# Four-layer attention and expert network on one core: sixteen expert tiles of the second layer moved into the routed part of the last group

### Which function is being tuned?

```python
x = x + attention0(layernorm(x), ctx)         # layer 0: 16 heads, position bias
x = x + routed_ffn0(layernorm(x))             # 2 of 8 experts + a shared one
x = x + attention1(layernorm(x), ctx)         # per row, 16 x 16 heads
x = x + expert_ffn1(layernorm(x))             # the change acts here
x = x + attention2(...); x = x + quantized_ffn2(...)
x = x + attention3(...); x = x + expert_ffn3(layernorm(x))

def expert_ffn1(x):                           # 8 experts, 2 for each token, hidden 512
    probs = softmax(x @ router); w, idx = top_k(probs, 2); w = softmax(w)
    # for each token: sum over its 2 experts of w * (silu(x@gate_e) * (x@up_e)) @ down_e
```

### What does the change do?

When three of the four groups have made their lists, a first plan counts the full tiles of each expert's list (length shifted right by 7) and takes up to 16 of them. These 16 "early" tiles run at set places in the stretch after the last group: their products stand on TensorE between the routed steps, their silu and result copies on ScalarE, and their gates between the pieces on VectorE. They use banks 0 to 3 and weight buffers of their own, and the routed steps get banks 4 and 5 where they had 0 to 5. The routed steps are unrolled. The later plan leaves out what was taken, so the loop goes over 23 tiles. The zeros for the result list in HBM are written in thirds during the groups' turns, and not after the last one; the third phase's weights load after early tile 7 is issued.

```diff
+EARLY = 16
+LOOPS = {1: (MOE_TILES - EARLY) // 2, 3: MOE_TILES // 2}
+EARLY_AT = {"opening": [0, 1], "counted": [2], 0: [3], 1: [4], 2: [5, 6], 3: [7], "rest": [8, 9], "first": [10, 11],
+            "logits": [12], "lists": [13, 14, 15]}
...
+                def zero_results(at):
+                    sp.dma_start(yrows[at, :, :].rearrange("a p (r d) -> p (a r) d", d=D), rep(ZERO[:, 0:D], ZCHUNK)).then_inc(sem("results_zeroed"), 16)
...
+                    sp.wait_ge(sem("early_planned"), 1)
+                    filled(jf, GROUPS - 2, ("acc", "y", T - 1))
+                    for j in range(2):
+                        early_rows(j)
+                        early_up(j)
+                        early_down(j)
+                    for j in range(-1, EARLY - 2):
+                        if j + 3 < EARLY:
+                            filled(jg, 0, ("ex", j + 1))
+                            early_rows(j + 3)
+                            filled(jg, 0, ("eu", j + 1, h - 1))
+                            early_up(j + 3)
+                        if j >= 0:
+                            filled(jg, 0, ("acc", "ey", j))
+                            early_down(j + 2)
+                            early_store(j)
+                        if j == EARLY_AT[GROUPS - 1][-1]:
+                            load_third_phase()
+                    filled(jg, 0, ("eu", EARLY - 2, h - 1))
+                    sp.wait_ge(sem("tiles_planned"), 1)
+                    load_up(0, 0)
...
+            def early_up(j):
+
+                u, hc = j % 2, HIDS[1] // P
+                w = WUP["early"][u].rearrange("p (c n) -> p c n", c=KC)
+                pe.wait_ge(sem(f"rows_loaded{u}"), 16 * (j // 2 + 1))
+                ps, b = fill(jg, 0, ("ex", j))
+                for c in range(KC):
+                    last = pe.transpose(ps[:, c * P:(c + 1) * P], XS[:, u, c * P:(c + 1) * P], ident[:, :])
+                last.then_inc(bank_full[b], 1)
+                pe.wait_ge(sem(f"up_loaded{u}"), 16 * (j // 2 + 1))
+                ready(jg, 0, ("ex", j))
+                for s in range(hc // 2):
+                    ps, b = fill(jg, 0, ("eu", j, s))
...
+            def early_down(j):
+
+                u, hc = j % 2, HIDS[1] // P
+                w = WDN["early"][u].rearrange("p (c n) -> p c n", c=hc)
+                pe.wait_ge(sem(f"down_loaded{u}"), 16 * (j // 2 + 1))
+                ps, b = fill(jg, 0, ("acc", "ey", j))
+                for c in range(hc):
+                    if c % 2 == 0:
+                        ready(jg, 0, ("eu", j, c // 2))
+                    last = mm(ps[:, 0:D], HTE[:, u, c, :], w[:, c, :], c == 0, c == hc - 1)
+                last.then_inc(bank_full[b], 1)
+
+            def early_tiles(where):
+                for j in EARLY_AT[where]:
+                    if j + 1 < EARLY:
+                        early_up(j + 1)
+                    early_down(j)
...
+            early_up(0)
+            early_tiles("opening")
             routed_start()
-            with pe.Fori(0, GROUPS) as g:
+            early_tiles("counted")
+            for g in range(GROUPS):
                 routed(g)
+                early_tiles(g)
             routed_end()
-            layer1_logits(j2, 0, GROUPS - 1)
-            list_ranks(j2, 0, GROUPS - 1)
+            early_tiles("rest")
+            early_tiles("first")
+            layer1_logits(jg, 0, GROUPS - 1)
+            early_tiles("logits")
+            list_ranks(jg, 0, GROUPS - 1)
+            early_tiles("lists")
...
+            def early_silu(j):
+
+                u = j % 2
+                ps, b = full(jg, 0, ("ex", j))
+                act.activation(xsT[:, 2 + u, :, :], ps[:, 0:D].rearrange("p (c n) -> p c n", c=KC), ACT.Copy).then_inc(bank_empty[b], 1)
+                for s in range(HIDS[1] // P // 2):
+                    ps, b = full(jg, 0, ("eu", j, s))
+                    act.activation(SGE[:, b, :], ps[:, 0:256], ACT.Silu).then_inc(sem("silu_slots"), 1)
+
+            def early_result(j):
+
+                u = j % 2
+                ps, b = full(jg, 0, ("acc", "ey", j))
+                act.wait_ge(sem(f"y_stored{u}"), 16 * (j // 2 + PRIMED))
+                act.activation(YS[:, u, :], ps[:, 0:D], ACT.Copy).then_inc(bank_empty[b], 1)
...
+            def early_gates(j):
+
+                u = j % 2
+                for s in range(HIDS[1] // P // 2):
+                    ps, b = full(jg, 0, ("eu", j, s))
+                    dve.wait_ge(sem("silu_slots"), HIDS[1] // P // 2 * j + (s + 1))
+                    tt(HTE[:, u, 2 * s:2 * s + 2, :], ps[:, 256:512].rearrange("p (c n) -> p c n", c=2),
+                       SGE[:, b, :].rearrange("p (c n) -> p c n", c=2), ALU.mult).then_inc(bank_empty[b], 1)
...
+            def plan_early():
+
+                r = plan_row
+                full_tiles(False)
+                tile_starts()
+                d(tt(r(NEWROW), r(FIRSTROW), r(REGION0), ALU.subtract))
+                d(dve.tensor_scalar(r(TAKEN), r(FIRSTROW), -1.0, float(EARLY), ALU.mult, ALU.add))
+                settle()
...
+                J = MOE_TILES if rows else MOE_TILES - EARLY
...
                 for g in range(GROUPS):
                     routed_pairs(g)
-                    late.some(5)
+                    late.some(4)
                     for t in range(T):
                         routed_gate(g, t)
                         late.some(1)
                     if g == LAST_SHIFT:
                         late.until("shifted")
-                    late.some(2)
+                    late.some(1)
                     routed_sum(g)
-                late.some(5)
+                    for j in EARLY_AT[g]:
+                        early_gates(j)
+                        late.some(5 if j == EARLY_AT[2][0] else 0)
+                late.some(6)
                 routed_end()
+                for j in EARLY_AT["rest"]:
+                    early_gates(j)
+                    late.some(7)
...
+            def last_plan():
+
+                j = EARLY_AT["lists"]
+                early_gates(j[0])
+                plan_tiles(False)
+                early_gates(j[1])
+                prepare3()
+                early_gates(j[2])
```

More of the change, by code:

```diff
@@ L76 @@
 UNIT_RING = {"s": SCORE_RING, "p": PROB_RING, "o": PROB_RING}
+EARLY_RING = [0, 1, 2, 3]
+ROUTED_RING = [4, 5]
+GAP_RING = {"ex": EARLY_RING, "eu": EARLY_RING}
+GAP_RING.update({name: ROUTED_RING for name in ("cnt", "gt", "ow", "gu", "hs", "dn", "xT3", "lg1", "rk")})
+EARLY_AT = {"opening": [0, 1], "counted": [2], 0: [3], 1: [4], 2: [5, 6], 3: [7], "rest": [8, 9], "first": [10, 11],
+            "logits": [12], "lists": [13, 14, 15]}
 class BankPlan:
@@ L85, in __init__, with phase @@
         self.acc = 0
-    def phase(self, keys, turns, ring=None, side=()):
+    def phase(self, keys, turns, ring=None, side=(), rings=UNIT_RING):
         if ring is not None:
@@ L191, in build @@
     jf = bp.phase(k1f, GROUPS - 1)
[L192 to L195, removed]
+    gap_keys = [("cnt",), ("gt",)]
+    for g in range(GROUPS):
+        gap_keys += [("ow", g)] + [("gu", g, t) for t in range(T)] + [("hs", g)]
+    gap_keys += [("dn",)] + l1_keys
+    for j in range(EARLY):
+        gap_keys += [("ex", j)] + [("eu", j, c) for c in range(HIDS[1] // P // 2)] + [("acc", "ey", j)]
+    jg = bp.phase(gap_keys, 1, None, (), GAP_RING)
     def moe_steps(h, kind):
@@ L222, in moe_keys, with moe_plan @@
         return keys
[L224 to L228, removed]
+    def moe_plan(layer):
+        h = HIDS[layer] // P // 2
+        kinds = (("start", 1), ("loop", LOOPS[layer] - 1), ("end", 1))
         plans = {"first": ([], bp.phase([("xsT", 0)], 1))}
@@ L412, in build @@
         LORA_B = BIG[0:16, 3072 + D:3072 + 2 * D]
-        WB = [BIG[:, 6144 * u:6144 * (u + 1)] for u in range(2)]
+        WUP = {1: [BIG[:, 3072 * u:3072 * u + 2048] for u in range(2)], 3: [BIG[:, 6144 * u:6144 * u + 4096] for u in range(2)],
+               "early": [BIG[:, 6592:8640], BIG[:, 9664:11712]]}
+        WDN = {1: [BIG[:, 3072 * u + 2048:3072 * (u + 1)] for u in range(2)], 3: [BIG[:, 6144 * u + 4096:6144 * (u + 1)] for u in range(2)],
+               "early": [BIG[:, 8640:9664], XN[:, :, :].rearrange("p t n -> p (t n)")]}
         SG0 = BIG[:, 7168:8704].rearrange("p (b n) -> p b n", b=len(RING))
@@ L481, in build @@
         maski = AO[:, 1, P:2 * P].bitcast(I32)
-        R0 = lambda i, n=E: BIG[:, 10240 + TILES * E * i:10240 + TILES * E * i + TILES * n].rearrange("p (t e) -> p t e", t=TILES)
-        R0CMP = [BIG[:, 1024 * i:1024 * (i + 1)] for i in range(2)]
+        R0 = lambda i, n=E: BIG[:, 4224 + TILES * E * i:4224 + TILES * E * i + TILES * n].rearrange("p (t e) -> p t e", t=TILES)
+        R0CMP = [BIG[:, 2176 + 1024 * i:2176 + 1024 * (i + 1)] for i in range(2)]
         out_rows = out.rearrange("t p n -> (t p) n")
@@ L573, in ctx_loads @@
                 load_ctx2(slice(last * T, GROUPS * T))
+                zero_results(slice(0, 1))
```

(177 more changed lines are left out.)

167 lines of the change are left out of this document (94 added, 73 removed).

### What did one profiled run look like?

One profiled execution on the slowest core, in us unless ns is written; L12 is line 12 of the kernel. 1 busy time (PEld: TensorE's weight loads), 2 busy tenths in 40 slices (PEclk: granted clock), 3 DMA queues, 4 the chain that ended last, 5 costly groups with the idle time before them and its releaser, 6 DMA issues. The chain is left out here.

```text
span 1715.1 us, 26091 instructions
## 1 busy us (share of the span) xinstructions
PE 1327.7 (77%) x8177; PEld 1078.8 (63%) x8189; DVE 832.6 (49%) x2298; ACT 433.3 (25%) x1098; POOL 287.6 (17%) x306
## 2 busy tenths in 40 slices
PE   5877587685636248998988786877439999999997
PEld 3554444453423147888875565655329999999996
DVE  2258868778778731221233848485632222222222
ACT  2635245244112001111132232322101111111111
POOL 2010030020100020000023435351421111111111
PEclk9786686588777579999988898888759999999999
DMA  9992010010192258888820011100047888888884
GB/s 343 346 289 61 1 62 0 0 61 0 39 310 95 98 203 290 289 296 297 293 67 25 17 33 38 37 26 13 25 180 278 318 315 314 313 317 313 313 315 165
DMA packets 116307, 291.38 MB, mean 170 GB/s; under 512 B 8192, under 2 KB 90528, under 8 KB 101024
## 3 DMA queue, kind: packets, MB, share of 16 engines
q1 hardware_dynamic: 106032, 273.00, 45.5%
q0 software_dynamic: 10224, 17.77, 4.1%
HBM read 218.84 MB, written 71.90 MB: 170 GB/s over the span
## 5 line engine op out<-in xcount | busy, mean ns | idle before, releaser
L725 PE MATMUL bank<-norm_cols,work 128*128 128x128 f32 x3744 | 461.8, 277 | 20.8 <-DMA work<-in_moe 19.6
L725 PEld LDWEIGHTS bank<-norm_cols,work 128*128 128x128 f32 x3744 | 449.0, 193 | 38.8 <-issue 21.5
L1536 DVE TENSOR_TENSOR extra<-bank,span 128x256 f32<-128x256 f32 x234 | 99.2, 425 | 465.1 <-ACT span L1343 465.1
L725 PE MATMUL bank<-work,extra 128*128 128x256 f32 x936 | 240.0, 380 | 0.0
L1343 ACT ACTIVATE span<-bank 128x256 f32<-128x256 f32 x234 | 89.9, 384 | 541.9 <-PE bank L725 523.4
L725 PEld LDWEIGHTS bank<-work,extra 128*128 128x128 f32 x936 | 160.4, 191 | 12.5
L2634 POOL DMA_INDIRECT out_x<-att_rows,slot_token x39 | 60.7, 1556 | 378.0 <-ACT att_rows L1353 313.6
L2455 POOL TENSOR_TENSOR rstd<-var_eps,neg_half 128x4 f32<-128x4 f32 x17 | 17.3, 1018 | 501.6 <-DVE var_eps L1548 501.6
L725 PE MATMUL bank<-weights,norm_cols 128*128 128x512 f32 (+1 forms) x192 | 89.2, 614 | 12.2 <-ACT norm_cols L1374 5.5
L725 PE MATMUL bank<-work 128*128 128x256 f32 (+4 forms) x260 | 70.7, 418 | 28.0 <-ACT work L1374 12.7
L1280 ACT ACTIVATE work<-bank,row_max 128x128 f32<-128x128 f32 x256 | 69.8, 392 | 41.2 <-DVE row_max L1598 41.1
(11 more groups left out here) (330 smaller groups left out, 1965.6 us busy)
## 6 DMA issues: line engine op xcount, KB each, us to landing
work<-in_moe SPq DMA_DIRECT2D x78, 1024.0 KB, 7.5
work<-in_moe SPq DMA_DIRECT2D x39, 2048.0 KB, 7.8
work<-in_moe SPq DMA_DIRECT2D x39, 512.0 KB, 6.1
expert_rows_in<-zero SPq DMA_DIRECT2D x3, 5590.0 KB, 47.1
expert_rows_in<-zero SPq DMA_DIRECT2D x3, 5504.0 KB, 36.0
expert_rows_out<-zero SPq DMA_DIRECT2D x3, 5504.0 KB, 33.7
att_cols<-expert_rows_in SPq DMA_DIRECT2D x39, 130.0 KB, 2.0
att_cols<-expert_rows_in SPq DMA_DIRECT2D x39, 128.0 KB, 3.3
```

The source lines that it names most:

```text
L725: return pe.matmul(o, l, r, start=a, stop=z)
L1536: return dve.tensor_tensor(o, a, b, op)
```

### How fast was the old version?

| what | value |
|---|---|
| median of three runs | 1708.67 us |
| profiled execution, its own time | 1716.88 us |
| its span in the profile | 1715.1 us |
| TensorE matmul busy | 1327.7 us (77%) |
| VectorE busy | 832.6 us (49%) |
| ScalarE busy | 433.3 us (25%) |
| GpSimd busy | 287.6 us (17%) |
| all DMA | 291.38 MB, 170 GB/s over the span |

### What was predicted before the run?

The prediction took the loop as bound by TensorE and the stretch before it as paced by VectorE, with 93 us of TensorE idle. Its sum was 1708.7 - 101 + 37 = 1645 us, with a range of 1620 to 1676 us.

### Did it help?

Faster: a run takes 2.6% less time than it did.

The changed kernel takes 1665.38 us, the median of four runs (1660.63 to 1672.57), beside 1708.16 us for the kernel before (four runs in the same series). The ratio is 0.974, with a 95% interval of 0.971 to 0.978: 43 us or 2.5% faster by the medians, 20 us above the forecast point and inside its range.

A forecast was written before the change was run, and what follows sets the result against it.

The forecast's parts named there:

- the forecast was 101: Loop over the expert tiles: sixteen tiles fewer at 6.3 us each take 101 us off the path to the end.
- 15 to 20 us in which TensorE still waits: Stretch between last group and loop: TensorE still waits 15 to 20 us for a fixed order of pieces.
- the forecast of 185 us for the stretch: Stretch between last group and loop: grows from 148 us to about 185 us, 37 us longer.
- 110 us of tiles beside 55 us of old work: TensorE in the stretch: some 110 us of early tiles beside 55 us of old work, which gets a little shorter.
- The clock: TensorE in the stretch: busier, its granted clock should rise to an estimated 0.8 or 0.9, from 0.56, 0.72 and 0.50.
- VectorE as the pace of the stretch before: Stretch in the kernel before: VectorE, with 110 us busy in 148 us, sets the pace; TensorE is idle for 93 us.
- a forecast of 130: VectorE in the stretch: 14 us of gates and perhaps 5 us of first plan bring its work to 130 us.
- The last tiles also cover the 12 us in which the loop's first rows and weights were awaited: End of the stretch: the last early tiles fill the 12 us wait for the loop's first rows and weights.
- DMA is no limit: Loads in the stretch: 26 MB more in 185 us, beside 164 GB/s in the middle stretch before, do not limit.
- The way to a slower kernel: Stretch: TensorE stays at lower clock, routed steps wait behind tiles; stretch 256 us, kernel 1716 us; chance of slower 0.03.

### Why was the prediction right about the gain, and 20 us short of the time?

**The main cause, as forecast.** The kernel became 43 us faster because sixteen tiles left a loop in which each costs 6.3 us, and came back in a stretch where TensorE had idle time. The loop went from 246.5 to 147.0 us, 99.5 us less; the forecast was 101. The stretch between the last group and the loop went from 147.9 to 202.7 us, 54.9 us more. With no early tile, but every other edit kept, the kernel took 1711.6 us beside 1708.7 us before (ratio 1.0002 to 1.0035), so the moved zeros, the unrolled steps, the fewer banks and the shorter plan together bring nothing of the gain.

**The step that was mis-sized** is "15 to 20 us in which TensorE still waits", a term of the forecast of 185 us for the stretch and so of 1645 us for the kernel. TensorE waits 57 us of the 203. The forecast of the work, 110 us of tiles beside 55 us of old work that "gets a little shorter", was too high in turn: TensorE is busy for 146 us, of which the pieces of old work, added up in its timeline, are about 42 us (54 us before) and the tiles the other 104 us. So the stretch came out at 203 us instead of 185: 37 to 42 us more of waiting, 19 us less of work. That the two partly cancel is luck; with the waiting alone mis-sized the time would have been some 1685 us, outside the range. The waits are 14 us at the opening, where the first tile's rows and weights come after the plan; 7 us behind the attention's exponentials; 6 us for loads issued behind the third phase's weights; 7 us for the last rows' norm and 7 us for the scatter ahead of the loop; the rest, some 16 us, is mostly 0.6 to 2.4 us in each tile for ScalarE's copy of its columns.

**The clock** rose as forecast, to 0.87 over the stretch (0.65 before), and to 1.00 in the 48 us in which TensorE hardly waits. A tile's up products take 3.8 us there and 5.9 to 6.6 us after the waits of 14, 7 and 6 us, so each of these waits costs 2 to 3 us more than its length.

**Who sets the pace.** With half of the early up products left out, 28 us of TensorE work, the stretch became 17.4 us shorter. With 24 us of VectorE's attention work left out it became 6.3 us shorter. Both were single runs. TensorE sets most of the length now, where the forecast had VectorE as the pace of the stretch before; 110 us of VectorE work are 123 us now, against a forecast of 130.

**"The last tiles also cover the 12 us in which the loop's first rows and weights were awaited"** was half right. TensorE's last wait of the stretch fell from 22.7 to 7.4 us; the 12 us stood in no row that the prediction named. From VectorE's last slot index to the first rows of the loop it is 19.8 us before (600.6 to 620.4) and 19.9 us after (656.8 to 676.75): GpSimd's eight scatters and their landing. TensorE did early tiles for part of that and still waited 7.4 us at its end. And the way there grew: from the transposed rows to that slot index it takes 12.8 us before (587.9 to 600.6) and 20.1 us after (636.7 to 656.8), because the rank product and the second small exponential stand in order behind tiles 12 and 13. VectorE waits 6.94 us in one go there. TensorE's last wait in the kernel before, and this one of VectorE in the changed kernel (start us, busy us, instruction, idle before):

```profile
620.41 0.69 PE L966 MATMUL bank<-ident,att_cols 128*128 128x128 f32 x2 [22.68 <-DMA att_cols<-expert_rows_in]
...
654.93 0.17 DVE L2125 TENSOR_SCALAR small<-small 128x4 f32<-128x4 f32 x1 [6.94 <-ACT small L1481]
```

**"DMA is no limit"** held for the mean over the stretch, 181 GB/s at a DMA share of 0.53, and not where the third phase's weights are loaded. These fifteen loads are issued in one run, which took 8.6 us, on the same queue as the tiles' loads (594.7 to 603.3 us), and from 594 to 614 us the 16 DMA engines had hardly any idle time (share 1.02, 362 GB/s); TensorE waited 5.7 us for the tile behind them. How much of that is the late issue and how much the full engines, no run separates. With that run moved five tiles later, the first plan made earlier and two copies put ahead of the exponentials, the stretch was 194 us and the time 1657.6 us: the wait for loads only moved to the last tile's down weights, 7.07 us. "DMA: Bandwidth & Descriptors" in the Trainium skill ("Queues, rings and completion order") says that SyncE's transfers share one row of rings and that each DMA engine takes up descriptors in ring order; the trace agrees in so far as tile 11's rows, issued right behind the run, took 7.0 us until TensorE could use them, where such loads have medians of 2.1 and 3.8 us.

**The way to a slower kernel**, 1716 us with a TensorE that stays at its lower level, did not come about: the granted clock of the stretch rose to 0.87.

What stays open: how much of the 57 us could be had by a better order. The one attempt gave 9 us where 17 to 23 were forecast, and no run made a single one of its three edits alone.

### What carries over to other kernels?

Work that moves from a loop at full rate into a stretch with idle time is worth the idle time that it can really use: here TensorE's work in a stretch with 93 us of idle time grew by 91 us, and used 37 us of it. Count for the return not only the free time of the engine, but each place where the fixed order of another engine or of the load queue stands between the moved pieces. A mean rate can hide a burst: the DMA share was 0.53 over the stretch, and 1.02 in the 20 us around one of the waits. Before shortening one wait, look what the instruction behind it waits for: two of three waits that were shortened here came back, one within the same tile and one four tiles on.

### What did the runs show of the hardware that was not expected?

A wait of 7 us on TensorE cost the tile behind it 2.6 us more in up products (6.39 us beside 3.81 us): the mean granted clock, 1.00 in the 48 us ahead of the wait, was 0.61 over these products, near the lower level, and 1.00 again in the 10 us after them. On ScalarE an early tile that stands next to an exponential made it change its table there and back, 1.28 us each: there are ten table loads in the stretch, where there were six. Five of them are those for the early tiles' silu, in the group of instructions by line (busy us, mean ns, idle before):

```profile
L1455 ACT ACT_TABLE_LOAD x5 | 6.4, 1283 | 0.1
```
